# Loading the third stage's expert weights from ScalarE's queue in two separately awaited halves, and widening a 4-byte constant to 64 bytes

### What is the reference?

```python
def _L1_ffn_ref(x, weight, bias):                 # second block
    ...
    acc = jnp.matmul(Cx.astype(jnp.int32), CB.T.astype(jnp.int32))
    out_i8 = acc.astype(jnp.float32) * (row_absmax[:, None] / 127.0) * (SCB[None, :] / 127.0)
    ...
def _L2_ffn_ref(x, base_w, base_b, A, B, router_w):   # third block
    base_out = jnp.einsum('bsi,oi->bso', x, base_w) + base_b
    res_hidden = jnp.einsum('bsi,ri->bsr', x, A)
    logits = jnp.einsum('bsi,ei->bse', x, router_w)
    probs = jax.nn.softmax(logits, axis=-1)
    topw, topi = jax.lax.top_k(probs, TOP_K)
    topw = topw / (jnp.sum(topw, axis=-1, keepdims=True) + 1e-06)
    combine = jnp.sum(jax.nn.one_hot(topi, num_experts, dtype=x.dtype) * topw[..., None], axis=-2)
    delta = jnp.einsum('bse,bsr,eor->bso', combine, res_hidden, B)
    return base_out + delta * SCALING
def reference(...):
    ...
    x = x + _L1_ffn_ref(_L1_cond_ref(x, ...), ...)
    x = x + _L2_ffn_ref(_L2_cond_ref(x, ...), ...)
    x = x + _L3_ffn_ref(_L3_cond_ref(x, ...), ...)
```

### What was edited?

The two halves of the load move from SyncE's program to the end of ScalarE's second-stage program, after a wait for the last int8 product; each half has its own semaphore, and the first four copies wait for the first half alone. The constant `eps` grows from 4 to 64 bytes a partition, which moves the addresses of all buffers allocated behind it.

```diff
@@ sync of phase_l1
         x2_out(NT - 1)
-        sp.wait_ge(f_mm, 2 * NT)
-        for h in range(2):
-            sp.dma_start(K["B_raw"][:, 4 * h:4 * h + 4, :], A["l2_B"][:, 4 * h:4 * h + 4, :]).then_inc(K["low_loaded"], 16)
         windows_in(NT - 1)
@@ scalar of phase_l1, after its loop over the tiles
+        act.wait_ge(f_mm, 2 * NT)
+        for h in range(2):
+            act.dma_start(K["B_raw"][:, 4 * h:4 * h + 4, :], A["l2_B"][:, 4 * h:4 * h + 4, :]).then_inc(K["low_loaded"][h], 16)
@@ scalar of phase_l2
         def low_high(k0, k1):
-            act.wait_ge(K["low_loaded"], 32)
             act.wait_ge(prior["x2_made"], 2 * NT)
             for k in range(k0, k1):
+                if k % 4 == 0:
+                    act.wait_ge(K["low_loaded"][k // 4], 16)
                 act.copy(low[0][:, k, :], low_raw[:, k, :]).then_inc(low_hi, 1)
@@ scalar of phase_l3
-                act.activation(root[:, T:T + 1], ssq[:, T:T + 1], ACT.Sqrt, bias=eps[:], scale=1.0 / D).then_inc(rooted, 1)
+                act.activation(root[:, T:T + 1], ssq[:, T:T + 1], ACT.Sqrt, bias=eps[:, 0:1], scale=1.0 / D).then_inc(rooted, 1)
@@ build
-        K["low_loaded"], K["y3_stored"], K["x3b_stored"] = s.sems("low_loaded y3_stored x3b_stored")
-        K["eps"] = s.sb("eps", [P, 1])
+        K["y3_stored"], K["x3b_stored"] = s.sems("y3_stored x3b_stored")
+        K["low_loaded"] = s.slot_sems("low_loaded")
+        K["eps"] = s.sb("eps", [P, 16])
```

### Where does the old version spend its time?

The page is one execution under the profiler, slowest core; times in us unless marked ns, Lnnn a source line. Parts: engine busy times, 40 slices in busy tenths (PEclk is TensorE's granted clock), DMA queues, the critical chain, the costliest instruction groups (busy, mean ns, idle before and its releaser), DMA issues.

```text
span 1853.8 us, 22240 instructions
## 1 busy us (share of the span) xinstructions
PE 1741.4 (94%) x8396; PEld 1412.5 (76%) x8396; DVE 824.0 (44%) x1453; ACT 459.5 (25%) x694; POOL 340.2 (18%) x186
## 2 busy tenths in 40 slices
PE   7899847999799999999999999999999999999997
PEld 3578736878678888888668888888777888888876
DVE  4256578985524433443323333333272333333326
ACT  2344323433311111111132222221123222222212
POOL 1000011234223333333311111111201111111110
PEclk9899978999899999999999999999999999999999
DMA  8377323566533223332751111111292111111114
GB/s 308 95 193 191 114 71 124 180 194 220 207 97 117 93 95 106 117 93 83 200 178 56 46 46 45 45 45 46 98 333 69 46 46 46 45 45 45 46 57 159
DMA packets 126803, 205.80 MB, mean 111 GB/s; under 512 B 14436, under 2 KB 82092, under 8 KB 126124
## 3 DMA queue, kind: packets, MB, share of 16 engines
q1 hardware_dynamic: 109716, 158.41, 26.8%
q0 software_dynamic: 11264, 27.27, 4.6%
q10 hardware_dynamic: 5760, 19.27, 3.2%
HBM read 143.01 MB, written 61.89 MB: 111 GB/s over the span
## 4 chain that ended last, share of the span: by engine, by line
PE 72%; DVE 6%; DMA 5%; SPq 1%; issue 1%; ACT 1%; POOL 0%; DVEq 0%; ACTq 0%
PE pd L1410 24%; PE pu L1410 24%; PE l_po L1410 18%; PE pf L1410 2%; DMA scratch_x<-l_x 2%; PE l_py L1384 1%; PE l_pr L1368 1%; DVE row_peak L836 1%; DMA l_base_lo<-scratch_y_lo 1%; SPq L446 1%; DMA l_B_raw<-in_l_B 1%; DMA scratch_y_lo<-y_out_lo 1%; PE l_pc L1334 1%; DVE y1T L861 1%; ACT row_mag L791 1%
## 5 line engine op out<-in xcount | busy, mean ns | idle before, releaser
L1410 PE MATMUL pu<-l_base_hi,up_hi 128*128 128x512 f32 x640 | 253.4, 396 | 0.0
L1410 PE MATMUL pu<-l_base_lo,up_hi 128*128 128x512 f32 x640 | 252.9, 395 | 0.0
L1410 PE MATMUL pu<-l_base_hi,up_lo 128*128 128x512 f32 x640 | 252.9, 395 | 0.0
L1410 PE MATMUL pd<-down_hi,hid_hi 128*128 128x512 f32 x640 | 250.1, 391 | 2.9 <-issue 2.9
L1410 PE MATMUL pd<-down_hi,hid_lo 128*128 128x512 f32 x640 | 249.5, 390 | 0.0
L1410 PE MATMUL pd<-down_lo,hid_hi 128*128 128x512 f32 x640 | 249.5, 390 | 0.0
L1533 POOL TENSOR_TENSOR down_lo<-raw,down_hi 128x1024 fp32r<-128x1024 f32 x40 | 100.4, 2511 | 716.4 <-ACT down_hi L1546 716.4
L1698 DVE TENSOR_TENSOR hid_lo<-hidden,hid_hi 128x512 fp32r<-128x512 f32 x64 | 44.8, 701 | 406.4 <-ACT hid_hi L1607 406.4
L1638 DVE TENSOR_TENSOR acc<-pd,acc 128x512 f32<-128x512 f32 x224 | 144.0, 686 | 56.4 <-PE pd L1410 53.5
L1601 ACT ACTIVATE hidden<-pu 128x512 f32<-128x512 f32 x64 | 38.3, 598 | 474.5 <-PE pu L1410 474.5
L1410 PEld LDWEIGHTS pd<-down_hi,hid_hi 128*128 128x128 f32 x640 | 120.1, 188 | 29.7 <-issue 3.7
(11 more groups left out here) (244 smaller groups left out, 2850.9 us busy)
## 6 DMA issues: line engine op xcount, KB each, us to landing
X<-scratch_x SPq DMA_DIRECT2D x256, 64.0 KB, 2.7
l_x<-scratch_x SPq DMA_DIRECT2D x32, 512.0 KB, 4.8
raw<-in_up SPq DMA_DIRECT2D x32, 512.0 KB, 3.5
raw<-in_down SPq DMA_DIRECT2D x32, 512.0 KB, 4.2
x_in<-in_x SPq DMA_DIRECT2D x16, 512.0 KB, 4.2
scratch_x<-x_in SPq DMA_DIRECT2D x16, 512.0 KB, 3.3
scratch_x<-l_x SPq DMA_DIRECT2D x16, 512.0 KB, 5.1
scratch_y2T<-y2T SPq DMA_DIRECT2D x16, 512.0 KB, 3.0
```

The source lines that it names most:

```text
L1410: mm = pe.matmul(out, lhs[a], rhs[b], start=first and n == 0, stop=last and n == len(pairs) - 1)
```

### How fast was the old version?

| What | Value |
| --- | --- |
| Median of 3 runs | 1857.82 us (1857.61 to 1861.25) |
| The profiled execution's own time | 1855.62 us |
| Its span in the trace | 1853.8 us |
| PE busy | 1741.4 us (94%) |
| DVE, ACT, POOL busy | 824.0 (44%), 459.5 (25%), 340.2 us (18%) |
| Both loads of `l_B_raw`, issue to landing | 9.1 and 14.4 us |
| Load of `l_y` for tile 1, issued at 461.28 us, issue to landing | 4.4 us |
| DMA moved in 461 to 466, 466 to 472, 472 to 479 us | 346, 431, 246 GB/s |

### Did it help?

The kernel needs nearly the same time, 0.34% less.

| What | Before | After |
| --- | --- | --- |
| Median of 20 runs each | 1856.11 us | 1849.70 us |
| Ratio, 95% interval | | 0.9966 [0.9957, 0.9975] |
| The profiled execution's own time | 1855.62 us | 1848.27 us |
| Its span | 1853.8 us | 1846.4 us |
| Last int8 product: its last matmul starts | 453.69 us | 452.42 us |

The change is faster by 0.34%. The two profiled spans differ by 7.4 us, and the table says where. From there to the first `l_py` the kernel before takes 72.7 us and the changed one 72.9: the handover between the stages gained nothing. The last stage takes 915.1 us and 908.4 us: there are the other 6.7 us, less 0.6 us in between.

What follows compares the result with a forecast made beforehand. TensorE was taken to bound the kernel (94% busy), waiting for data where the change acts. The sum 7.6 + 2 - 2.5, about 7 us, with about 1 us counted in favour for addresses, led to 1850 us, from 1843 to 1857.

Steps and rivals of the forecast that it cites:

- the constant about 1 us: Buffers allocated behind `eps`: the wider constant moves addresses, which no row prices; counted as about 1 us in favour.
- The shorter idle time, 7.6 us: At the first expert matmuls: TensorE's idle time falls from 9.6 to about 2 us, gaining 7.6 us.
- The new wait of TensorE for tile 1's `l_y`, 2.5 us: At tile 1's `l_y`: its load queues behind 4 MB, lands near 470 us and costs TensorE about 2.5 us.
- The clock given back to the first expert matmuls, 2 us: First expert matmuls after the gap: ten paced about 0.43 against 0.23 us cost 2 us, which a short gap returns.
- The way to the other side: In the handover: the load delays windows and `l_y` some 12 us, TensorE stops twice, its clock falls twice; 1861 us.

### Why the predicted time was right and its reasons were not

The prediction gave 1850 us, from 1843 to 1857, and 1849.70 us was measured. The sum behind it was built on the wrong part of the change.

- **The main cause** is the wider constant. It moved the buffers behind it by 32 bytes against `l2_base`, so that half of the last stage's up matmuls follow each other after 227.2 ns instead of 233.3 ns: 5.9 us. With the constant widened alone the kernel took 1853.93 us beside 1857.50 us (ratio 0.9985 [0.9973, 0.9997]), and its trace was 5.9 us shorter from the last int8 product (the start of its last matmul) to the end (1381.7 us against 1387.6 us). The medians show 2.8 us of that (0.6 to 5.0 us), not all of the 6.4 us that the whole change gained in its first comparison. The prediction gave the constant about 1 us with the remark that no row prices it. This is the term that was mis-sized.
- **The shorter idle time, 7.6 us.** The step said that TensorE's idle time of 9.6 us at the end of the handover would shrink to 2 us, as the load is asked for sooner. It shrank, to 2.8 us, but not the handover: the first expert matmul came 35.9 us behind the last int8 product, before it was 35.6 us. With the load moved and the constant left narrow the kernel took 1856.40 us, ratio 1.0000 [0.9986, 1.0014].
- **Where that step failed.** It let the copies of the weights start when the first half had landed, near 464 us. The halves landed at 460.9 and 468.0 us, even sooner than it said, but the copies started at 474.31 us, since in ScalarE's order the shifted windows and the exponential come first, and the window loads landed late behind the 4 MB: the copy of the windows started at 471.88 us instead of 463.11 us. VectorE, too, waited 11.16 us for that exponential, and its eight subtractions, which the step had done by 478 us, began at 476.72 us, 0.9 us sooner than before, and lasted 9.2 us. The prediction followed the load and left out what else stands ahead of its reader. The Trainium skill, page "DMA: Bandwidth & Descriptors", section "Issuing engines are not separate DMA queues", says that DMAs of ScalarE and SyncE run on the same 16 DMA engines and interleave. The trace agrees: another issuer gave the load no way of its own, and it pushed back SyncE's windows by 8.8 us.
- **The new wait of TensorE for tile 1's `l_y`, 2.5 us.** It came, with 4.6 us, and 1.8 us more for 16 small matmuls at the lower clock (3.70 us instead of 1.91 us).
- **The clock given back to the first expert matmuls, 2 us.** In the profiled execution most of it was not: the granted clock was 0.66 from 489 to 494 us against 0.54 before, with seven expert matmuls 0.43 us behind the one ahead of them instead of eight. With the load moved and the constant left narrow, and in the changed kernel run once more, none was slow. But in each of these the clock fell behind the new stop at `l_y` (in the first, 0.85 in the mean of 453 to 476.5 us, where it had been 1.00), and no term of the sum had that.
- **The way to the other side** was named rightly (the load holds up the windows and `l_y`, TensorE stops twice, its clock falls twice), but as a case that costs 3 us in all. It was the real case, and it cost about what the earlier start gained: from the last int8 product to the third stage's first mixing matmul it took 72.9 us, before 72.7 us. With half of the load held back behind `l_y` that takes 64.6 us, and the kernel took 1844.17 us, with all of it early 1854.44 us beside it (ratios 0.9931 [0.9909, 0.9954] and 0.9978 [0.9966, 0.9991] to the kernel before).
- **Luck.** That 1850 us was met is luck: a gain of 7 us in the handover did not come, and one of 5.9 us came in the last stage from what was counted as 1 us.

What stays open: the medians give the constant alone 0.15% and the whole change 0.34%, then 0.22% when it was run again, and the intervals overlap. With every buffer 32 bytes further the up matmuls keep the fast pace, and yet the kernel took 1857.13 us (ratio 1.0002 [0.9982, 1.0022]). The traces of the widened constant alone and of the whole change are 5.9 to 7.2 us shorter than before from the last int8 product on. Ahead of it the profiled runs differ by up to 7.6 us (the last int8 product comes between 452.42 and 460.04 us), and whether some of that belongs to the addresses was not tried.

### What carries over to other kernels?

Before crediting an edit, cut both traces at events that all runs have (last product of a stage, first of the next) and compare the lengths between them: a gain that builds up evenly over a stage that the edit doesn't touch is a pace, and points at addresses. A constant that changes its size can move every buffer behind it, and is an experiment of its own. When a large load is asked for sooner, list the loads that are wanted before it and the instructions that stand ahead of its reader: here 2 MB early and 2 MB behind the small wanted load made the handover 8 us shorter, and 4 MB early gained nothing.

### What did the runs show of the hardware that had not been expected?

The pace of back-to-back matmuls of 128 by 512 whose weights are reloaded each time changed with the distance in bytes between the weights and the moving operand in a partition. All rows below are at the higher clock, worked out from starts in the traces; distances are from the compiled programs' addresses, as weights minus moving operand, modulo 256. `up0` and `up1` hold the weights of the last stage's up matmuls, `hid` those of its down matmuls, and "constant ahead" is the changed kernel with the constant allocated ahead of `l2_base`, which moves `l2_base` by 64 bytes; it took 1841.68 us beside 1857.50 us.

| Weights, moving operand | Kernel | Distance mod 256 | ns a matmul |
| --- | --- | --- | --- |
| `up0`, `l2_base` | before | 32 | 233.3 |
| `up1`, `l2_base` | before | 224 | 233.3 |
| `up0`, `l2_base` | after | 64 | 233.3 |
| `up1`, `l2_base` | after | 0 | 227.2 |
| `up0`, `l2_base` | constant ahead | 0 | 226.7 |
| `up1`, `l2_base` | constant ahead | 192 | 228.9 |
| `crT`, `l2_B` | before and after | 192 | 229.0 to 229.1 |
| `hid`, `down` | before and after | 0 | 228.0 to 228.2 |
| `hid`, `down` | constant ahead | 0 | 226.7 |
| `z`, `cbT` (int8 product) | before and after | 0 | 229.2 to 229.4 |

Distances 32, 64 and 224 gave 233.3 ns, distances 0 and 192 gave 226.7 to 229.4 ns, up to 2.9% less, and shifting both operands together by 32 bytes changed nothing. The distance is not all of it: at distance 0 the rows spread by 2.7 ns, and the `hid` matmuls went from 228.0 to 226.7 ns when neither of their operands had moved. The same rows fit modulo 512, and why the distance matters is not shown. The Trainium skill, page "TensorE: Matmul & The Clock Gate", section "Back-to-back issue gap", gives N / 2.4 + 2.5 ns for the isolated gap of warm matmuls (those at the higher clock), by which 512 columns are an estimated 215.8 ns, and a sustained spacing of about 131 ns for 512 columns. No matmul stream of this kernel comes near either: the best blocks measured 226.7 ns, and here the measurement decides. The page "SBUF — State Buffer" of the Trainium skill, section "A bandwidth-pool intuition that's wrong (but worth ruling out)", lists a second, independent read port for loading weights. By that the distance between the two operands would not be expected to matter, and the paces of 233.3 and 227.2 ns differ from it; whether the coupling sits at that port no run shows.
